# Attention's values in plain float32 with the exponentials moving, in four column groups

**Profiler page.** How to read it: one execution, slowest core, us unless ns; L and a number is a source line. 1 busy time by engine, 2 the same in 40 slices (tenths; PEclk the granted TensorE clock), 3 DMA queues, 4 the chain that set the end, 5 groups by cost and what they waited for, 6 DMA issues and landing times.

```text
span 900.6 us, 13650 instructions
## 1 busy us (share of the span) xinstructions
PE 862.9 (96%) x4976; PEld 572.6 (64%) x4976; DVE 420.7 (47%) x733; ACT 246.3 (27%) x343; POOL 354.1 (39%) x279
## 2 busy tenths in 40 slices
PE   4899999999999999999999999999999987999997
PEld 3787545556555556565555555655555677788886
DVE  5873443444444344444443444444334479754521
ACT  2454122222222222222222222222222284411220
POOL 3342043333333343333333433333334376745752
PEclk9999555555555555555555555555555589999999
DMA  8555100011000000100000001120000010000000
GB/s 214 158 181 168 29 20 21 21 34 28 21 21 21 21 21 21 35 25 20 20 20 20 20 20 37 44 70 20 20 20 20 3 58 1 1 27 1 27 27 27
DMA packets 20008, 35.69 MB, mean 40 GB/s; under 512 B 3757, under 2 KB 10977, under 8 KB 19972
## 3 DMA queue, kind: packets, MB, share of 16 engines
q1 hardware_dynamic: 18738, 33.20, 12.3%
q0 software_dynamic: 304, 1.33, 0.7%
q10 hardware_dynamic: 930, 0.67, 0.3%
HBM read 23.10 MB, written 11.80 MB: 39 GB/s over the span
## 4 chain that ended last, share of the span: by engine, by line
PE 90%; DVE 5%; POOL 2%; issue 2%; DMA 1%; ACT 0%; ACTq 0%; POOLq 0%; DVEq 0%
PE ps L1056 22%; PE ps L1022 22%; PE ps L938 11%; PE ps L1059 6%; PE ps L1023 6%; PE ps L1146 6%; PE ps L1076 6%; PE ps L1075 5%; PE ps L1012 2%; POOL h_l L451 1%; DVE mneg L788 1%; PE ps L907 1%; PE ps L933 1%; DMA wa_sb<-in_L_cond_ba 1%; PE ps L917 1%
## 5 line engine op out<-in xcount | busy, mean ns | idle before, releaser
L231 POOL TENSOR_TENSOR pt_lo<-pt 128x1024 f16<-128x1024 f32 x126 | 210.9, 1684 | 420.2 <-ACT pt L544 420.2
L788 DVE TENSOR_REDUCE mneg<-ps 128x1 f32<-128x1024 f32 (+7 forms) x256 | 193.7, 758 | 345.2 <-PE ps L1023 344.6
L544 ACT ACTIVATE pt<-ps 128x1024 f32<-128x1024 f32 (+1 forms) x160 | 150.2, 939 | 469.3 <-PE ps L1059 469.2
L1022 PE MATMUL ps<-k_st,q_st 54*128 54x512 f32 (+3 forms) x384 | 215.3, 627 | 1.3 <-DVE mneg L788 0.8
L1056 PE MATMUL ps<-q_st,k_st 56*128 56x512 f32 (+3 forms) x384 | 214.8, 625 | 0.0
L1075 PE MATMUL ps<-v_sb,pt 128*128 (+1 forms) x1152 | 128.7, 232 | 0.7 <-DVE csum L774 0.7
L1076 PE MATMUL ps<-v_sb,pt_lo 128*128 (+1 forms) x1152 | 125.8, 230 | 0.0
L1022 PEld LDWEIGHTS ps<-k_st,q_st 54*128 54x128 f32 x384 | 99.9, 300 | 32.1 <-issue 7.2
L1056 PEld LDWEIGHTS ps<-q_st,k_st 56*128 56x128 f32 x384 | 99.6, 299 | 28.3
L1076 PEld LDWEIGHTS ps<-v_sb,pt_lo 128*128 128x128 f16 x1152 | 116.3, 129 | 0.1
L1075 PEld LDWEIGHTS ps<-v_sb,pt 128*128 128x128 bf16 x1152 | 115.6, 124 | 0.9 <-DVE csum L774 0.9
(11 more groups left out here) (134 smaller groups left out, 877.0 us busy)
## 6 DMA issues: line engine op xcount, KB each, us to landing
q_st<-qk_scratch SPq DMA_DIRECT2D x96, 72.0 KB
k_st<-qk_scratch SPq DMA_DIRECT2D x96, 72.0 KB
qk_scratch<-qk_st SPq DMA_DIRECT2D x12, 512.0 KB, 3.1
x_sb<-in_x SPq DMA_DIRECT2D x4, 576.0 KB, 6.0
out<-x_sb SPq DMA_DIRECT2D x4, 576.0 KB, 3.0
qk_scratch<-qk_st SPq DMA_DIRECT2D x4, 384.0 KB, 4.2
wa_sb<-in_L_cond_Wa POOLq DMA_DIRECT2D x1, 1296.0 KB, 8.8
raw<-in_L_cond_W SPq DMA_DIRECT2D x1, 1296.0 KB
```

The source lines that it names most:

```text
L231: return engine.tensor_tensor(pt_lo[r][:, cols], w, w.bitcast(bf16).rearrange("p (n e) -> p n e", e=2)[:, :, 1], ALU.subtract)
L544: nc.scalar.activation(pt[(r - 1) % 3][:, GOFF[g]:GOFF[g] + GW[g]], slot_of(i - 1, g)[:, 0:GW[g]], ACT.Exp, scale=SCALE).then_inc(exp_done, 1)
L788: nc.vector.tensor_reduce(mneg[:, r, i:i + 1], src, axis=AX.X, op=ALU.max, negate=True).then_inc(max_used, 1)
L1022: mm(slot[:, c0:c1], q[0:SR, i * P:(i + 1) * P], k[0:SR, c0:c1], start=True, stop=c1 < (i + 1) * P)
```

**Timings so far.**

| what | us |
|---|---|
| median of three runs | 898.73 |
| the three runs | 902.03, 896.01, 898.73 |
| the profiled execution's span (its own time is not listed apart from the three runs) | 900.6 |
| TensorE busy (matmul) | 862.9, 96% |
| TensorE weight loads busy (overlapping) | 572.6, 64% |
| VectorE, GpSimd, ScalarE busy | 420.7, 354.1, 246.3 |

**Computes.**

```python
# B, L, D, H = 2, 1024, 288, 16 heads of 18; float32
def _attn(x, Wq, Wk, Wv, Wp, bp):
    q, k, v = (heads(x @ W) for W in (Wq, Wk, Wv))          # b h t 18
    scores = einsum('bhqd,bhkd->bhqk', q, k) / sqrt(HD)
    scores = where(triu(ones, k=1), -inf, scores)           # causal
    w = softmax(scores, axis=-1)
    ctx = einsum('bhqk,bhkd->bhqd', w, v)
    return merge(ctx) @ Wp + bp
sh_msa, sc_msa, g_msa, sh_mlp, sc_mlp, g_mlp = split(silu(c) @ Wa + ba, 6)
x = x + g_msa * _attn(modulate(ln(x), sh_msa, sc_msa), ...)
x = x + g_mlp * (silu(modulate(ln(x), sh_mlp, sc_mlp) @ W1 + b1) @ W2 + b2)
```

**Modification.** The values stay one float32 part, padded to 32 columns (18 values, a one, zeros). They become the weights, and the exponentials, whole float32, move. Four key tiles at a time write to four groups of 32 output partitions; ScalarE copies the 128 x 1024 result to SBUF, and eight products with a constant 0/1 matrix `sel` add the four groups and turn queries back onto the partitions. VectorE divides by the denominators. The splits of exponentials and values and GpSimd's part in the heads are gone, the score groups are six (1024 and 512 columns by turns) instead of five, and the loop over heads is unrolled.

```diff
-    GROUPS = [[0], [1, 7], [2, 6], [3, 5], [4]]
+    GROUPS = [[(0, 0, L)], [(4, 4 * P, L)], [(1, P, L), (7, 7 * P, L)], [(3, 3 * P, 7 * P)],
+              [(2, 2 * P, L), (6, 6 * P, L)], [(3, 7 * P, L), (5, 5 * P, L)]]
-    VALUES_AT = [[2, 3, 4], [5], [6, 7], [], [], [], [], []]
-    EARLY_VALUES = [0, 1]
+    VALUES_AT = {0: 0, 1: 1, 2: 2}
+    OUT_T_AT, SELECT_AT, NORM_AT = 1, 5, 6
+    VW = 32
+    OUT_T = (6, 7)
...
-    v_sb = place("v_sb", [P, HEADS, TQ, 3 * VP], bf16, av)
+    v_sb = place("v_sb", [P, HEADS, TQ, VW], f32, av)
...
+            def out_t_copy(m):
+                act.wait_ge(pv_ready, m + 1)
...
+                nc.scalar.activation(out_t[:, m % 2, :], out_t_ps[:, :], ACT.Copy).then_inc(out_t_ready, 1)
...
+            def normalized(n):
+                dve.wait_ge(sel_ready, n + 1)
+                nc.vector.reciprocal(rden[:, n % 2, :], selected[:, :, HD]).then_inc(rden_ready, 1)
...
-            def weighted_values(n, r, i):
...
-                for kt in range(i + 1):
...
-                    mm(pv[:, i:i + 1, :], hi, v, start=kt == 0, stop=False)
-                    last = mm(pv[:, i:i + 1, :], pt_lo[r][:, cols], v, start=False, stop=kt == i)
+            def weighted_values(n, turn):
+                if turn == 0:
+                    pe.wait_ge(exp_done, NG * (n + 1))
+                    pe.wait_ge(out_t_ready, n)
+                if turn == 1:
+                    pe.wait_ge(ctx_ready, n)
+                for j in range(4):
+                    kt = j if turn < 2 else TQ - 1 - j
+                    q0, q1 = (kt * P, CHUNK) if turn == 0 else (max(kt * P, CHUNK), L)
+                    last = mm(out_t_ps[32 * j:32 * j + VW, q0:q1], v_sb[:, n, kt, :], pt[n % 3][:, KOFF[kt] + q0:KOFF[kt] + q1],
+                              start=turn < 2, stop=turn != 1, skip_group_check=True)
+                if turn == 2:
+                    last.then_inc(pv_ready, 1)
...
+            def selections(n):
+                pe.wait_ge(out_t_ready, n + 1)
+                for i in range(TQ):
+                    last = mm(selected[:, i, :], out_t[:, n % 2, i * P:(i + 1) * P], sel[:, 0:VP], start=True, stop=True)
+                last.then_inc(sel_ready, 1)
```

More of the change, by code:

```diff
@@ L45, in conditioned_transformer_block @@
     NK = D // KC
-    GROUPS = [[0], [1, 7], [2, 6], [3, 5], [4]]
-    GW = [sum(L - P * kt for kt in g) for g in GROUPS]
-    GOFF = [sum(GW[:g]) for g in range(len(GROUPS))]
+    GROUPS = [[(0, 0, L)], [(4, 4 * P, L)], [(1, P, L), (7, 7 * P, L)], [(3, 3 * P, 7 * P)],
+              [(2, 2 * P, L), (6, 6 * P, L)], [(3, 7 * P, L), (5, 5 * P, L)]]
     NG = len(GROUPS)
+    GW = [sum(q1 - q0 for _, q0, q1 in g) for g in GROUPS]
+    PT_ORDER = [0, 2, 4, 1, 3, 5]
+    GOFF = {g: sum(GW[x] for x in PT_ORDER[:at]) for at, g in enumerate(PT_ORDER)}
     PCOLS = sum(GW)
     KOFF = {}
-    for g, kts in enumerate(GROUPS):
+    for g, pieces in enumerate(GROUPS):
         at = GOFF[g]
-        for kt in kts:
-            KOFF[kt] = at
-            at += L - P * kt
+        for kt, q0, q1 in pieces:
+            assert KOFF.setdefault(kt, at - q0) == at - q0
+            at += q1 - q0
     ORDER = [7, 3, 6, 2, 5, 1, 4, 0]
-    VALUES_AT = [[2, 3, 4], [5], [6, 7], [], [], [], [], []]
-    EARLY_VALUES = [0, 1]
-    SCORES_T_AT = [[], [], [0], [1], [2], [3], [4], []]
-    LO_VECTOR_AT, SUMS_AT = {1: 1}, 3
-    WARM_AT = 3
+    SCORES_T_AT = [[], [], [0], [1], [2], [3], [4], [5]]
+    VALUES_AT = {0: 0, 1: 1, 2: 2}
+    OUT_T_AT, SELECT_AT, NORM_AT = 1, 5, 6
+    VW = 32
+    OUT_T = (6, 7)
+    W1_AT = 26
     STATS_LAG = 3
@@ L128, in conditioned_transformer_block @@
     m_t = place("m_t", [P, 3, 2, P], f32r, a2)
-    csum = place("csum", [P, 3, TQ, VP], f32, a2)
-    rden = place("rden", [P, 3, TQ], f32, a2)
+    rden = place("rden", [P, 2, TQ], f32, a2)
+    sel = place("sel", [P, VW], f32, a2)
     stacks_end = a2[0]
     pt = [place(f"pt{i}", [P, PCOLS], f32, a2 if i < 2 else pt3_at) for i in range(3)]
-    pt_lo = [place(f"pt_lo{i}", [P, PCOLS], f16, a2 if i < 2 else pt3_at) for i in range(3)]
+    out_t = place("out_t", [P, 2, L], f32, a2)
     a3 = [area]
@@ L158, in conditioned_transformer_block @@
     hs = place("hs", [P, 3, CHUNK], f32, ar)
-    V_HEADS_1 = -(-3 * F * 4 // (TQ * 3 * VP * 2))
-    V_HEADS_2 = -(-(3 * F + MF * D + D) * 4 // (TQ * 3 * VP * 2))
+    V_HEADS_1 = -(-3 * F * 4 // (TQ * VW * 4))
+    V_HEADS_2 = -(-(3 * F + MF * D + D) * 4 // (TQ * VW * 4))
     assert V_HEADS_2 <= HEADS - 3
@@ L185, in conditioned_transformer_block @@
             "ln_step", "std_ready", "mod_copied", "xn_ready", "t_ready", "y_ready", "xh_ready", "xl_ready", "xt_used"))
-        qk_ready, qk_hi, qk_evac, v_ready, v_hi, v_evac, v_mid, v_split = (sem(n) for n in (
-            "qk_ready", "qk_hi", "qk_evac", "v_ready", "v_hi", "v_evac", "v_mid", "v_split"))
+        qk_ready, qk_hi, qk_evac, v_ready, v_evac, v_const = (sem(n) for n in (
+            "qk_ready", "qk_hi", "qk_evac", "v_ready", "v_evac", "v_const"))
         qk_out = [sem(f"qk_out{m}") for m in range(5)]
@@ L194, in conditioned_transformer_block @@
             "ones_ready", "max_ready", "max_used", "mt_ready", "mt_hi", "mt_used", "st_ready", "exp_done"))
-        lo_vector, lo_pool, pv_ready, pv_used, rden_ready, ctx_ready = (sem(n) for n in (
-            "lo_vector", "lo_pool", "pv_ready", "pv_used", "rden_ready", "ctx_ready"))
+        pv_ready, out_t_ready, sel_ready, rden_ready, ctx_ready, zeroed = (sem(n) for n in (
+            "pv_ready", "out_t_ready", "sel_ready", "rden_ready", "ctx_ready", "zeroed"))
         wp_ready, res1_ready, x2_ready, w1_ready, h_ready, hh_ready, hl_ready, w2_ready, res2_ready, x3_ready = (
@@ L212, in conditioned_transformer_block @@
         slot1 = ps[:, 2, :]
-        st_slot = [ps[:, 3:5, :].rearrange("p a c -> p (a c)"), ps[:, 5:7, :].rearrange("p a c -> p (a c)")]
-        pv = ps[:, 7, 0:TQ * 3 * VP].rearrange("p (i c) -> p i c", i=TQ)
-        Y_CREDIT, XL_CREDIT, XT_CREDIT, V_CREDIT, VS_CREDIT = 3, 6, 2, CT, 2
+        st_slot = [ps[:, 3:5, :].rearrange("p a c -> p (a c)"), ps[:, 5, :]]
+        out_t_ps = ps[:, OUT_T[0]:OUT_T[1] + 1, :].rearrange("p a c -> p (a c)")
+        selected = ps[:, OUT_T[1], 0:TQ * VP].rearrange("p (i c) -> p i c", i=TQ)
+        Y_CREDIT, XL_CREDIT, XT_CREDIT, V_CREDIT = 3, 6, 2, CT
         WP_CREDIT, RES_CREDIT, H_CREDIT, HS_CREDIT, W2_CREDIT = CT, CT, 3, 3, 2
@@ L221, in conditioned_transformer_block, with slot_of @@
         GATE_BANKS = [0, 1, 2, 7]
[L223 to L236, removed]
+        def slot_of(g):
+            return st_slot[g % 2]
         wp_stage = raw[:, :, 3 * D:4 * D]
@@ L279, in _, with load_stacks @@
                                          qk_st[at:at + n, m, :, :].bitcast(f32)).then_inc(qk_out[m], 16)
-            def load_stacks(n, r):
+            def load_stacks(n):
+                r = n % 3
                 q, k = stack(q_st, r).bitcast(f32), stack(k_st, r).bitcast(f32)
@@ L285, in load_stacks, with maximum_rows @@
                     to = slice(part * HD, (part + 1) * HD)
-                    sp.dma_start(q[to, :], qk_dram[qe, 0, bass.ds(n * HD, HD), :]).then_inc(stacks_in[r], 16)
-                    sp.dma_start(k[to, :], qk_dram[ke, 1, bass.ds(n * HD, HD), :]).then_inc(stacks_in[r], 16)
-            def maximum_rows(n, r):
+                    sp.dma_start(q[to, :], qk_dram[qe, 0, n * HD:(n + 1) * HD, :]).then_inc(stacks_in[r], 16)
+                    sp.dma_start(k[to, :], qk_dram[ke, 1, n * HD:(n + 1) * HD, :]).then_inc(stacks_in[r], 16)
+            def maximum_rows(n):
+                r = n % 3
                 for e, in_place in enumerate((mt_hi, mt_used)):
@@ L298, in _ @@
             sp.wait_ge(v_ready, TILES)
-            load_stacks(0, 0)
+            load_stacks(0)
             sp.wait_ge(ones_ready, 1)
@@ L304, in _ @@
                              ones[0:2, :].bitcast(f32).unsqueeze(1).to_broadcast([2, TQ, P])).then_inc(ones_in, 16)
[L305 to L326, removed]
+            load_stacks(1)
+            load_stacks(2)
+            for n in range(1, HEADS + 1):
+                maximum_rows(n - 1)
+                if 2 <= n and n + 1 < HEADS:
+                    sp.wait_ge(st_ready, NG * (n - 1))
+                    load_stacks(n + 1)
+                if n == W1_AT:
+                    sp.wait_ge(pv_ready, V_HEADS_1)
+                    load_weight(sp, raw1, W1, w1_in)
+                    load_bias(sp, raw1[RR:RB, FULL, :], b1, w1_in)
             sp.wait_ge(pv_ready, V_HEADS_2)
@@ L389, in pool_first @@
                         lo_of_transposed(2 * j + par + 1, 2 * j + par + 1, 1 - par)
[L390 to L395, removed]
             with pool.Fori(0, B - 1) as j:
@@ L399, in _ @@
             pool_first(B - 1, True)
[L401 to L428, removed]
             pool.wait_ge(pv_ready, HEADS - 1)
             split_weight(w1_hi, w1_split, w1_h, w1_l, raw1, F)
```

(178 more changed lines are left out.)

10 lines of the change are left out of this document (2 added, 8 removed).

**Forecast.** TensorE was taken to bound the attention stage; a head of 9.6 + 5 + 2.1 = 16.7 us, about 17.5 with part at low clock, saves 80 us over 32 heads, plus a few from value splits: 815 us, range 715 to 1070.

**After the run.** The edit cost 5.0% of the run time.

The changed kernel takes 942.12 us (939.11 to 944.59, four runs) against 897.88 us: a ratio of 1.0495 with a 95% interval of 1.0459 to 1.053. It is slower, and the time lies on the other side of the one that was forecast, inside the range. The profiled execution took 940.23 us, with a span of 938.4 us against 900.6 before.

The account below looks back on a forecast made before the run.

Parts of the forecast that it names:

- the rise of TensorE's clock: In the heads: new products lift the clock for most of each head, cutting 16 us of scores and masks to 9.6.
- That TensorE bounds the heads: Attention stage: TensorE, busy 614.84 of 620 us, sets the time; changes on ScalarE, VectorE and GpSimd are off that path.
- The values' products at 5 us: Per head: 4608 float32 columns cost between 2.9 us side by side and 9 us in single file; 5 expected.
- the forecast's own price: Values' products: 288 columns of a plain float32 product cost up to 0.56 us at the full clock.
- The selections at 2.1 us: Per head: eight added float32 products, sixteen records at 0.13 us each at the full clock.
- A head of 17.5 us: Head time with part of it still at the low clock: 2.5 us less than before, 80 us over 32 heads.
- The way to the other side: Clock stays at 1.2 GHz: a head takes 24.4 us, 4.4 more, making 1040 us; slower by over 1%: 0.43.
- The value splits ahead of the heads: Stage ahead of the heads: the value splits there save a few us.

**Why the prediction was wrong.**

The main cause: a head got more TensorE work than it lost, and the rise of TensorE's clock on which the forecast rested paid back only a part. At 1.2 GHz a head of the changed kernel takes 24.85 us against 19.98 us before. The eight selections are 3.4 us of it (with seven of them cut, heads without a rise took 21.87 us) and the four passes of float32 over one pass another 3.9 us (20.91 us with the products taken on the upper bf16 halves, in one pass). The float32 products bring the clock to 2.4 GHz for 6.83 us in most heads, which saves 4.5 us there (24.85 to 20.3 us); that pays for their own extra passes, and with one pass and no rise the kernel took 944.14 us against 942.12. What is not paid for are the selections: with seven of the eight left out of the one-pass kernel as well, which leaves out most of the result, the time went from 944.14 to 851.34 us, below the 897 us of before. About a third of the loss is elsewhere: behind the last head the way to the projection grew from 20.2 to 32.7 us.

Point by point:

- That TensorE bounds the heads, and that the lost splits on the other engines bring nothing there: right. TensorE is busy in all of the 620 us from 120 to 740 us of the span, in which it had been busy for 614.84 before.
- The values' products at 5 us, between one behind the other (9 us) and wholly side by side (2.9 us, both at the full clock; by the forecast's own price, 0.56 us for 288 columns, three turns of 512 make 3.0): the size came out near, and they ran wholly side by side. The three turns took 5.8 us in a head that stayed at 1.2 GHz and 4.6 us in one with a rise. A turn of four groups of 512 columns took 1.94 us at 1.2 GHz in four passes and 0.62 us in one, tails included. In one pass, a product of 512 columns took 0.609 us on average and one of 128 columns 0.288 us, so 512 columns without the tail are about 0.43 us, an estimate from these two; the difference of 1.32 us is about three times that. The Trainium skill (FP8 and Floating Point Precision, TensorE Precision Notes) gives true float32 four passes through the array; the trace agrees, with that 1.32 us.
- The selections at 2.1 us, by the price of the full clock: this term was too small. They stand where the clock is low again, and took 3.46 us, 0.22 us for each of 16 records.
- The clock, which was to rise "for most of each head": this step failed. The granted clock was 0.65 over the heads, at 2.4 GHz for 6.83 of some 20.3 us in 27 heads and not at all in three. A head of 17.5 us was forecast on it, against 19.98 before; measured, the mean of the 31 spans from one head's opening to the next is 20.73 us, 19.89 before. The forecast took the rise for something that dense products bring and that then lasts. With seven selections cut, the same sequence of instructions had a rise in 14 heads of 30 and none in 16, and none of its rises lasted longer than 6.83 us. With dense float32 products put in place of those seven selections the kernel took 1022.47 us, 112 us more than without them. The Trainium skill (TensorE: Matmul & The Clock Gate, What's actually happening) says that the throttled state is the default and that activity releases it. The trace agrees only in part: the float32 products did bring the clock up, but being busy was not enough, as the kernel before kept the engine busy for 614.84 of 620 us at a granted clock of 0.51.
- The way to the other side, 24.4 us a head if the clock does not rise: its head came out within half a microsecond (24.85 us), but in three spans and not in all.
- The value splits ahead of the heads, which were to save "a few us": the first head opens 0.6 us earlier.
- The way behind the last head was not in the sum. Of the 12.5 us by which it grew, TensorE is busy in 6.3 (24.4 us against 18.2) and idle in the rest. VectorE's order is not its cause (with the last head's division put first the kernel took 941.15 us). ScalarE now starts its rounding of W1, which stands ahead of the context rows that the projection needs, 20.9 us after the last opening instead of 10.1: its last exponentials come 5.9 us later, and the last head's result has to be waited for and copied first. No run shows what this order alone costs.

What stays open is what decides which heads show a rise. It is not the instructions, since heads with the same ones differ; with the three turns run together 29 of 30 heads had one, but 20 of these lasted only 3.41 us, and the kernel took 931.76 us. The trace of the changed kernel points to the time at which a head comes: behind the head without a rise that opens at 263.68 us the next rise begins 5.2 us after its head's opening, and it begins later within the head, little by little, up to 6.3 to 6.4 us in the last two heads before the next one without (676.69 us). No run tests this.

**What to carry to other kernels.**

Cost a replacement at the clock that the stage has now, and book a rise of the clock as a gain only for the stretch that a run shows. A product that only turns and adds a result still pays for its weight loads: eight small float32 products took 3.4 us a head, and all the values' products that the change removed about 4.0 (an estimate from one row of the kernel before, 96.4 us for 864 of them). When two ways of doing a thing tie, cut the parts one at a time: here cutting the passes, the selections and both showed within a few us what each part was worth.

**What the runs showed of the hardware.**

- Four groups of 32 output partitions, each with its own float32 weights and its own moving data, ran side by side: eight records for four products of 512 columns in 1.94 us at 1.2 GHz.
- A float32 product with 128-column weights and 19 moving columns cost two records of 0.22 us each at 1.2 GHz, and the loads of these weights kept the engine's load side busy for 105.9 us, 3.3 us a head. The Trainium skill (TensorE: Matmul & The Clock Gate, LDWEIGHTS) times a load by its columns, about 0.107 us for 128; by that the 16 loads would be 1.7 us, an estimate from that page, and the measured 3.3 us decides.
- A TensorE that is busy without a break can stay at 1.2 GHz: with the values' products in one pass it was busy for all of 620 us at a granted clock of 0.50. The rises seen within the heads of these runs lasted 3.41 or 6.83 us, in heads with equal instructions.
